# A selective scan in instructions of 784 columns instead of pairs of 448

## Time and profile before

| | before |
|---|---|
| three runs, us | 6085.56, 6093.4, 6100.98 (median 6093.4) |
| profiled execution: time, span, us | 6093.26, 6091.6 |
| busy in the span, us: PE, DVE, ACT, POOL | 4713.6, 4211.2, 3123.2, 1935.3 |
| scans on DVE (L871), whole program | 896 instructions, 963.7 us busy |
| drive products on DVE (L859) | 308 instructions, 335.9 us busy |
| drive products on POOL (L896) | 140 instructions, 290.3 us busy |
| products with C on POOL (L903) | 448 instructions, 921.5 us busy |
| first and last matmul into `ps_dt`/`ps_du` of the main part | about 760 to 2058 us |
| DVE, POOL, PE busy in 1360 to 1560 us of the span | 195.26, 183.12, 152.00 of 200 us |
| granted clock of PE there | 0.64 of full speed |

### The profile page before, as it was taken

How to read it: one execution, slowest core, us unless ns; L and a number is a source line. 1 busy time by engine, 2 the same in 40 slices (tenths; PEclk the granted TensorE clock), 3 DMA queues, 4 the chain that set the end, 5 groups by cost and what they waited for, 6 DMA issues and landing times. The chain is left out here.

```text
span 6091.6 us, 97055 instructions
## 1 busy us (share of the span) xinstructions
PE 4713.6 (77%) x25200; PEld 1569.6 (26%) x25200; DVE 4211.2 (69%) x5378; ACT 3123.2 (51%) x6526; POOL 1935.3 (32%) x1978
## 2 busy tenths in 40 slices
PE   5875077777777656999784999899999999997638
PEld 1221011111111113555461222222222222222213
DVE  2355899999999722444456888888888888882232
ACT  2434555555555323222201877777777777786204
POOL 0110189999999721000100111111111111221211
PEclk9966566666666668888755999999999999998859
DMA  5334501111111143000234222222222222221502
GB/s 112 97 125 159 194 25 38 48 37 37 36 37 47 43 132 108 12 12 12 69 126 98 45 46 45 45 48 52 54 46 45 45 46 46 54 47 42 137 19 80
DMA packets 240051, 387.67 MB, mean 64 GB/s; under 512 B 82906, under 2 KB 193050, under 8 KB 239130
## 3 DMA queue, kind: packets, MB, share of 16 engines
q1 hardware_dynamic: 172922, 266.88, 17.8%
q0 software_dynamic: 60672, 110.96, 6.3%
q10 hardware_dynamic: 6048, 4.82, 0.3%
HBM read 244.52 MB, written 137.08 MB: 63 GB/s over the span
## 5 line engine op out<-in xcount | busy, mean ns | idle before, releaser
L1761 DVE TENSOR_REDUCE sb_att_pm<-att_ps_m 128x2 f32<-128x784 f32 (+10 forms) x1920 | 1873.1, 1026 | 383.1 <-PE att_ps_m L1720 326.2
L1743 ACT ACTIVATE sb_att_prob<-att_ps_s 128x448 f32<-128x448 f32 (+5 forms) x3744 | 1700.7, 534 | 593.1 <-PE att_ps_s L1691 511.9
L1786 POOL DMA_DIRECT2D mid_att<-sb_att_o x896 | 448.5, 501 | 2141.0 <-ACT sb_att_o L1750 2014.9
L1691 PE MATMUL att_ps_s<-sb_att_qb,sb_att_kb 64*128 64x448 bf16 (+5 forms) x3744 | 925.7, 355 | 133.4 <-ACT sb_att_prob L1743 54.9
L1706 PE MATMUL att_ps_o<-sb_att_prob,sb_att_vh 128*32 128x448 f32 (+5 forms) x7488 | 1004.2, 542 | 0.0
L871 DVE TENSOR_TENSOR_SCAN sb_scan_h<-scan_ps_dt,sb_scan_last,sb_scan_drive 128x448 f32<-128x448 f32 x896 | 963.7, 1130 | 7.5 <-ACT sb_scan_last L840 7.5
L903 POOL TENSOR_TENSOR sb_scan_ch<-sb_scan_h,sb_scan_mid 128x896 f32<-128x896 f32 x448 | 921.5, 2080 | 8.6 <-DVE sb_scan_h L871 8.0
L835 ACT ACTIVATE scan_ps_dt<-scan_ps_dt,sb_scan_a_neg 128x448 f32<-128x448 f32 x896 | 507.5, 604 | 598.9 <-PE scan_ps_dt L809 598.9
L1720 PE MATMUL att_ps_m<-sb_att_kb,sb_att_qb 64*128 64x392 bf16 (+10 forms) x3840 | 620.8, 352 | 147.5 <-DVE sb_att_pm L1761 81.6
L789 PE MATMUL scan_ps_du<-sb_scan_duq,sb_scan_sel 96*128 96x448 bf16 x896 | 364.9, 504 | 300.2 <-DMA sb_scan_mid<-mid_mamba 191.3
L1691 PEld LDWEIGHTS att_ps_s<-sb_att_qb,sb_att_kb 64*128 64x128 bf16 x3744 | 275.7, 93 | 980.0 <-ACT sb_att_prob L1743 871.2
(11 more groups left out here) (233 smaller groups left out, 4945.3 us busy)
## 6 DMA issues: line engine op xcount, KB each, us to landing
sb_att_qb<-mid_q_rows SPq DMA_DIRECT2D x768, 49.0 KB
mid_mamba<-sb_inp_res POOLq DMA_DIRECT2D x28, 1120.0 KB
sb_scan_mid<-mid_mamba SPq DMA_DIRECT2D x28, 896.0 KB
mid_dt_parts<-sb_dts_parts POOLq DMA_DIRECT2D x28, 672.0 KB
sb_att_kb<-mid_k_rows SPq DMA_DIRECT2D x128, 147.0 KB
mid_att<-sb_att_o POOLq DMA_DIRECT2D x896, 15.8 KB
sb_norm_o<-mid_att SPq DMA_DIRECT2D x84, 168.0 KB
mid_vals<-sb_qk_v SPq DMA_DIRECT2D x4, 3200.0 KB
```

The source lines that it names most:

```text
L1691: mult = pe.matmul(ps_s[s][:, live:CH], kb2[rows, p, k0:k0 + KT], qb2[rows, p, q0 + live:q0 + CH], start=True, stop=lo >= hi)
L1743: act.activation(prob[:, s, kt % 4, live:CH], ps_s[slot(p, tile, NT, NS)[0]][:, live:CH], ACT.Exp).then_inc(exps.sem, 1)
L1761: dve.tensor_reduce(pm[:, h, t, 2 * k:2 * k + 2], ps_m[s][:, :, 0:w], AX_X, ALU.max).then_inc(max_read.sem, 1)
L1786: pool.dma_start(A["att"][bass.ds(n * 4 + k, 1), :, c * CH:c * CH + CH].rearrange("g r t -> (g r) t"), o4[32 * k:32 * k + HD + 1, bank, :] ...
```

```diff
-POOL_PAIRS = (1, 4, 7, 10, 13)
+CS = 784
+NS = L // CS
+POOL_GROUPS = (1, 5, 8, 12, 15, 19, 22, 26, 29)
...
-    PER, GP = B * G // 2, G // 2
-    NDT, NDR, NH, NC = 4, 8, 16, 16
-    DT_LAG, SCAN_LAG, CH_LAG, KEEP_LAG, Y_LAG, END_LAG, STORE_LAG = 2, 3, 4, 4, 6, 9, 11
+    PER = B * G
+    NDT, NDR, NH, NC = 2, 4, 8, 8
+    DT_LAG, SCAN_LAG, CH_LAG, KEEP_LAG, Y_LAG, END_LAG, STORE_LAG = 2, 3, 4, 4, 6, 8, 10
...
+    banks = [slice(0, 512), slice(512, CS)]
...
-        ps_dt = [m.bank(f"ps_dt{i}") for i in range(NDT)]
-        ps_du = ctx.enter_context(nc.psum_tensor("scan_ps_du", [128, 2, 512], F32))
-        ps_y = [m.bank(f"ps_y{i}") for i in range(2)]
+        ps_dt = [ctx.enter_context(nc.psum_tensor(f"scan_ps_dt{i}", [128, 1024], F32)) for i in range(NDT)]
+        ps_du = ctx.enter_context(nc.psum_tensor("scan_ps_du", [128, 1024], F32))
+        ps_y = ctx.enter_context(nc.psum_tensor("scan_ps_y", [128, 1024], F32))
...
-                    for e in range(2):
-                        g = order_of[(2 * u + e) % G]
-                        mult = pe.matmul(ps_du[:, e, 0:CH], sel[:, g % 8, :], duq[:, p, g // 8, :],
+                    g = order_of[u % G]
+                    for cols in banks:
+                        mult = pe.matmul(ps_du[:, cols], sel[:, g % 8, :], duq[:, p, g // 8, cols],
                                          start=True, stop=True)
                     mult.then_inc(du_mm.sem, 1)
-                if item(Y_LAG) and item(Y_LAG)[1] % 2:
+                if item(Y_LAG) and item(Y_LAG)[1] % 4 == 3:
...
                     weighted.wait(pe, j * PER + u)
-                    for i in range(2 * u - 2, 2 * u + 2):
-                        q, r = divmod(order_of[i % G], 8)
-                        mult = pe.matmul(ps_y[p][32 * q:32 * q + 32, 0:CH], ysel[:, r, :], ch[:, i % NC, :],
-                                         start=r == 0, stop=r == 7, tile_position=(0, 32 * q))
+                    for cols in banks:
+                        for i in range(u - 3, u + 1):
+                            q, r = divmod(order_of[i % G], 8)
+                            mult = pe.matmul(ps_y[32 * q:32 * q + 32, cols], ysel[:, r, :], ch[:, i % NC, cols],
+                                             start=r == 0, stop=r == 7, tile_position=(0, 32 * q))
                     mult.then_inc(y_mm.sem, 1)
                 if item(DT_LAG):
...
-                    for i in (2 * u, 2 * u + 1):
-                        decays.wait(dve, j * (2 * PER) + i)
-                        dve.tensor_tensor_scan(h[:, i % NH, :], ps_dt[i % NDT][:, 0:CH], drive[:, i % NDR, :],
-                                               last[:, i:i + 1], ALU.mult, ALU.add).then_inc(scans.sem, 1)
+                    decays.wait(dve, j * PER + u)
+                    dve.tensor_tensor_scan(h[:, u % NH, :], ps_dt[u % NDT][:, 0:CS], drive[:, u % NDR, :],
+                                           last[:, u:u + 1], ALU.mult, ALU.add).then_inc(scans.sem, 1)
```

More of the change, by code:

```diff
@@ L706, in _ @@
                 pool.wait_ge(out[i], 16 * ITER)
-POOL_PAIRS = (1, 4, 7, 10, 13)
+CS = 784
+NS = L // CS
+POOL_GROUPS = (1, 5, 8, 12, 15, 19, 22, 26, 29)
 def selective_scan(nc, sems, A):
     G = E // DT_RANK
-    PER, GP = B * G // 2, G // 2
-    NDT, NDR, NH, NC = 4, 8, 16, 16
-    DT_LAG, SCAN_LAG, CH_LAG, KEEP_LAG, Y_LAG, END_LAG, STORE_LAG = 2, 3, 4, 4, 6, 9, 11
-    by_pool = [u % GP in POOL_PAIRS for u in range(PER)]
+    PER = B * G
+    NDT, NDR, NH, NC = 2, 4, 8, 8
+    DT_LAG, SCAN_LAG, CH_LAG, KEEP_LAG, Y_LAG, END_LAG, STORE_LAG = 2, 3, 4, 4, 6, 8, 10
+    by_pool = [u % G in POOL_GROUPS for u in range(PER)]
     kind = [sum(by_pool[v] == by_pool[u] for v in range(u)) for u in range(PER)]
@@ L727, in selective_scan @@
         a_neg, dp = m.sb("a_neg", [128, G]), m.sb("dp", [E, 1])
[L728 to L735, removed]
-        ps_dt = [m.bank(f"ps_dt{i}") for i in range(NDT)]
-        ps_du = ctx.enter_context(nc.psum_tensor("scan_ps_du", [128, 2, 512], F32))
-        ps_y = [m.bank(f"ps_y{i}") for i in range(2)]
+        dtq, duq = m.sb("dtq", [96, 2, 4, CS], BF16), m.sb("duq", [96, 2, 4, CS], BF16)
+        mid = m.sb("mid", [E, 2, DTP_ROW, CS])
+        last = m.sb("last", [128, PER])
+        drive = m.sb("drive", [128, NDR, CS])
+        dus = m.sb("dus", [128, 2, CS])
+        h = m.sb("h", [128, NH, CS])
+        ch = m.sb("ch", [128, NC, CS])
+        yz = m.sb("yz", [E, 2, CS])
+        ps_dt = [ctx.enter_context(nc.psum_tensor(f"scan_ps_dt{i}", [128, 1024], F32)) for i in range(NDT)]
+        ps_du = ctx.enter_context(nc.psum_tensor("scan_ps_du", [128, 1024], F32))
+        ps_y = ctx.enter_context(nc.psum_tensor("scan_ps_y", [128, 1024], F32))
         w_in, a_ready, cleared = m.sem("w_in"), m.sem("a_ready"), m.sem("cleared")
@@ L741, in selective_scan @@
         out = [m.sem(f"out{p}") for p in range(2)]
-        dt_mm, du_mm, decays = m.done("dt_mm", NDT), m.done("du_mm"), m.done("decays")
+        dt_mm, du_mm, decays = m.done("dt_mm", 2 * NDT), m.done("du_mm"), m.done("decays")
         driven, spread, pooled = m.done("driven"), m.done("spread"), m.done("pooled")
-        scans, weighted, y_mm = m.done("scans", NH), m.done("weighted", NH // 2), m.done("y_mm", NC // 4)
+        scans, weighted, y_mm = m.done("scans", NH), m.done("weighted", NH), m.done("y_mm", NC // 4)
         kept, y_done, steps = m.done("kept", PER), m.done("y_done"), m.sem("steps")
         block = ctx.enter_context(nc.Block())
-        def both(a):
-            return a.unsqueeze(1).broadcast_to([128, 2, CH])
         def read_before(pe, j, u):
@@ L762, in _ @@
                 sp.dma_start(t[:], A[a]).then_inc(w_in, 16)
-            with sp.Fori(0, NJ) as j:
+            with sp.Fori(0, NS) as j:
                 for b in range(B):
                     p, n = b % 2, j * B + b
-                    cols = bass.ds(j * CH + b * L, CH)
+                    cols = bass.ds(j * CS + b * L, CS)
                     y_done.wait_free(sp, n)
@@ L778, in _ @@
             pe.wait_ge(w_in, 64)
-            for item in flow(pe, NJ, PER, Y_LAG):
+            for item in flow(pe, NS, PER, Y_LAG):
                 if item(0):
                     j, u = item(0)
-                    b = u // GP
+                    b = u // G
                     p = b % 2
-                    if u % GP == 0:
+                    if u % G == 0:
                         pe.wait_ge(c_in[p], (j * 2 + b // 2 + 1) * 112)
                     read_before(pe, j, u)
-                    for e in range(2):
-                        g = order_of[(2 * u + e) % G]
-                        mult = pe.matmul(ps_du[:, e, 0:CH], sel[:, g % 8, :], duq[:, p, g // 8, :],
+                    g = order_of[u % G]
+                    for cols in banks:
+                        mult = pe.matmul(ps_du[:, cols], sel[:, g % 8, :], duq[:, p, g // 8, cols],
                                          start=True, stop=True)
                     mult.then_inc(du_mm.sem, 1)
-                if item(Y_LAG) and item(Y_LAG)[1] % 2:
+                if item(Y_LAG) and item(Y_LAG)[1] % 4 == 3:
                     j, u = item(Y_LAG)
-                    b, p = u // GP, u // GP % 2
-                    if u % GP == 1:
-                        y_done.wait_free(pe, j * B + b)
+                    if u % G == 3:
+                        y_done.wait_free(pe, j * B + u // G, 1)
                     weighted.wait(pe, j * PER + u)
-                    for i in range(2 * u - 2, 2 * u + 2):
-                        q, r = divmod(order_of[i % G], 8)
-                        mult = pe.matmul(ps_y[p][32 * q:32 * q + 32, 0:CH], ysel[:, r, :], ch[:, i % NC, :],
-                                         start=r == 0, stop=r == 7, tile_position=(0, 32 * q))
+                    for cols in banks:
[3 more added lines that the diff above has]
+                                             start=r == 0, stop=r == 7, tile_position=(0, 32 * q))
                     mult.then_inc(y_mm.sem, 1)
@@ L804, in _ @@
                     j, u = item(DT_LAG)
-                    p = u // GP % 2
-                    scans.wait_free(pe, j * (2 * PER) + (2 * u + 1), NDT)
-                    for i in (2 * u, 2 * u + 1):
-                        g = order_of[i % G]
-                        pe.matmul(ps_dt[i % NDT][:, 0:CH], sel[:, g % 8, :], dtq[:, p, g // 8, :],
+                    p, g = u // G % 2, order_of[u % G]
+                    scans.wait_free(pe, j * PER + u, NDT)
+                    for cols in banks:
+                        pe.matmul(ps_dt[u % NDT][:, cols], sel[:, g % 8, :], dtq[:, p, g // 8, cols],
                                   start=True, stop=True).then_inc(dt_mm.sem, 1)
@@ L823, in _ @@
             kept.start(act)
-            for item in flow(act, NJ, PER, KEEP_LAG):
+            for item in flow(act, NS, PER, KEEP_LAG):
                 if item(0) and by_pool[item(0)[1]]:
@@ L828, in _ @@
                     pooled.wait_free(act, j * n_pool + kind[u])
```

(61 more changed lines are left out.)

## The result

The changed kernel takes 6203.62 us (median of 4 runs, 6193.92 to 6214.88); the kernel before, on the same chip, 6089.48 us (4 runs, 6073.39 to 6100.98). The ratio is 1.0183, with a 95% interval of 1.0164 to 1.0201: slower by 114 us. The profiled execution took 6211.4 us, its span is 6209.7 us, 118.1 more than before.

The account below looks back on a forecast made before the run. VectorE was taken to bound the scan stage; -40 (work) + 86 (waits for ps_du) - 20 (old waits) + 10 (first load, drain) gave about +36 us, so 6130 us, 8 times in 10 between 6065 and 6190.

Parts of the forecast that it names:

- What bounds the stage, and the mechanism: Scan stage: VectorE, busy 195 of 200 us, sets it; longer output sums make it wait for the single ps_du.
- The fixed cost saved: VectorE in the scan stage: fewer, longer scans and products cut its work by about 40 us; scans 905 us against 963.7.
- The products: VectorE's drive products in the scan stage: 368 of 784 columns at 0.97 us, 357 us against 335.9.
- The waits for ps_du: Scan stage: VectorE waits for ps_du's next fill, behind output sums in TensorE's order; 86 us, less 20 of old waits.
- The gross sum: Scan stage, waits for ps_du behind sums in eight of 32 steps: 5.4 us, times 16 is 86 us.
- some 20 us of the old waits: Scan stage: old waits for ps_du already contained in the 86 us, so 20 us were subtracted.
- The three bursts in short steps: Scan stage, steps 1, 5 and 29, whose product GpSimd makes: a wait of 1.3 us each behind the sums.
- The five other bursts: Scan stage, the other five of eight steps with sums: a wait of 0.3 us each.
- The other stages don't change: All stages outside the scan stage, attention included: claimed to stay as they were, no time added.
- First load and drain: Start and end of the scan stage: a longer first load and drain add perhaps 10 us.

## Why the prediction was wrong in size and right in direction

The change makes the kernel slower mainly because the output sums of four groups, now 2.84 us in one burst instead of 1.48 to 1.72, stand in TensorE's order ahead of the spreading that VectorE needs next. With the columns of most sums left out the scan stage fell from 1427.6 to 1319.3 us, 108 us. Some 32 of the 118 us between the two profiled executions come from something else, the place of the attention stage's code. (A burst is the group of output sums issued together; VectorE's product for a group needs `ps_du`, the spread dt*u, and its scan needs the decays that ScalarE makes from `ps_dt`.)

- **What bounds the stage, and the mechanism: right.** VectorE was said to set the stage, and waits for the one copy of `ps_du` behind the sums were said to cost more than longer instructions save. VectorE's busy time fell by 15.2 us and its idle time rose by 99.9. Making the short steps (those whose product GpSimd makes) fall on every burst instead of none, with equal work, made the stage 98.7 us longer.
- **The fixed cost saved: mis-sized, 40 us forecast, 15 measured.** The forecast spread four scans' 4.27 us evenly, 1.07 us each, and compared a total of 963.7 us with one of 905. But a scan lasts 1.130 us, and the next begins before it ends, so each further scan of the four cost (4.27 - 1.13) / 3 = 1.047 us. Scans of 784 columns last 1.839 us; less the same overlap that is 1.76. The fixed part is then near 0.10 us and not 0.13, which is about 38 us for 384 scans fewer, not 59; in the trace the scans are busy 933.3 us instead of 963.7, 30 us less. The products came out nearly as forecast (358.8 us instead of 335.9).
- **The waits for ps_du: 66 us net forecast, 81 measured.** The gross sum was near (86 against 90.6), in part by luck. The step that failed was the subtraction: "some 20 us of the old waits" were taken off, but 11.8 of those 21.2 us were a single wait for the first load, which stays; only 9.4 us recurred. And within the sum errors cancelled. The three bursts in short steps were priced at 1.3 us each; the product behind them waited 1.71, 1.38 and 0.70 us in the median, 53.9 us in all against 62, and the clock is part of that: the chain from one fill of `ps_du` to the next took 5.0 us where TensorE was granted 0.50 of full speed throughout and 4.0 us where this rose on the way. The five other bursts were priced at 0.3 us each, 24 us in all. One of them, a step after a short one, cost 1.1 us each time (18.3 us in 16 passes), as TensorE began its chain when VectorE had only 1.05 us of its running scan left; one cost 7.3 us and one 1.1 us in all; and two lie ahead of a product that is GpSimd's, so that a scan waits instead (next point).
- **The waits of scans for their decays: left out, 17.5 us** (7.5 to 25.0). With bursts of 2.84 us the fills of `ps_dt` come late too, and where a short step follows, VectorE is ready for the scan before the exponential is done: two bursts in each pass of 32 steps, 17.5 and 8.8 us by the gaps ahead of these scans.
- **"The other stages don't change": wrong by 32 us.** This is the largest miss; no reason was given for it. The attention stage went from 2388.8 to 2420.7 us with the same work. Adding 160 idle instructions to TensorE ahead of the changed scan brought it back to 2391.7 us and the kernel from 6203.6 to 6183.1; adding 96 to the kernel before made it 2415.8 and the kernel 27 us slower (6090.95 to 6118.04). The Trainium skill, "Runtime: NRT & Kernel Launch", section "Instruction fetch mechanics", says that instructions are fetched in blocks of 16 KiB, 256 instructions, and that a taken branch to a target outside what is held stalls for the fetch. The trace agrees so far as 3.6 to 4.0 us of "issue" stand behind the jumps back of TensorE's attention loop, and as moves chosen by the remainder of 256 took an extra pause of 1.2 to 2.3 us away and brought it, six instructions further on in a loop that lay six instructions earlier. That it is the fetch of the second block behind the jump is inferred, no view shows the fetch, and no run tells 256 from a smaller period. Some 18 of the 32 us are the pause itself (an estimate, 12 iterations at 1.4 to 1.5 us), the rest goes with a longer stretch at TensorE's lower clock behind it: 264 us at 1.2 GHz in the stage against 220.
- **First load and drain: 10 us forecast, about 4 seen** (from the stage's first instruction of VectorE, at 743.7 and 737.7 us, to its first product, at 755.6 and 753.5).

The sum in measured terms: -15 for work, +81 for `ps_du`, +17.5 for decays, +1 for smaller waits, +32 for attention and +1 for the rest make 118, against 36 forecast.

## What to carry to other kernels

Before an instruction is made longer, look at what shares an in-order queue with the producer of a single buffer: here a tenth of a microsecond came back for each scan saved, while a burst longer by 1.1 to 1.4 us ahead of that producer cost 0.7 to 1.7 us wherever the consumer's step was short. If the work of a helper engine makes some steps of the bottleneck short, put those steps away from the bursts; that alone was worth 44 us of the scan stage here. A change to the length of unrolled code can move a later loop by tens of microseconds, so compare the stages that were not touched before a difference is put down to the edit.

## What the runs showed of the hardware

- Where a loop's code lies costs time: TensorE's attention loop takes 142 to 145 us per iteration in the kernel before and 144 to 147 in the changed one, by the distance between its jumps. Five kernels with different scans but the same shift of code (the changed kernel and the four with other sums or other steps for GpSimd) all had attention at 2411 to 2421 us.
- Less work for TensorE did not bring a higher clock. With most of the sums' columns left out its busy time in the scan stage fell from 995 to 919 us, and the mean granted clock from 0.67 to 0.52 of full speed, so nearly all of the stage ran at 1.2 GHz. The waits behind the sums were gone all the same.
- A scan over two PSUM banks in one instruction costs nothing at the border that shows: 709 ns more for 336 columns more, 2.11 ns a column, where twice a product's 1.04 would make 700 ns.
- The output sums ran mostly at the lower clock: 83 of the changed kernel's 128 bursts had a granted clock of 0.50 of full speed throughout and took 2.84 us each, the others down to 2.35 us. The mean was 0.53 over the bursts and 0.67 over the stage.
